# Moving batch two's preparation behind the first outputs of each group, on VectorE and TensorE

**Profile.** One profiled execution on the slowest core, in us unless ns is written; L12 is line 12 of the kernel. 1 busy time (PEld: TensorE's weight loads), 2 busy tenths in 40 slices (PEclk: granted clock), 3 DMA queues, 4 the chain that ended last, 5 costly groups with the idle time before them and its releaser, 6 DMA issues.

```text
span 669.9 us, 10601 instructions; the slowest of 8 cores (665.9 to 669.9 us)
## 1 busy us (share of the span) xinstructions
PE 644.0 (96%) x3280; PEld 307.6 (46%) x3280; DVE 313.5 (47%) x673; ACT 382.6 (57%) x550; POOL 189.5 (28%) x170
## 2 busy tenths in 40 slices
PE   1899999969999999999999999999999999999998
PEld 1555544434444444444445544444444444444443
DVE  4775474762664285437434444553270335126131
ACT  4889647770588178537822344578157618815750
POOL 1047994002400510250034667100330050033001
PEclk9999999979999999999999999999999999999999
DMA  8847999143541545155233000000340051034003
GB/s 234 304 57 113 182 223 177 40 155 126 173 143 63 169 152 175 46 186 187 95 113 139 1 1 2 0 1 1 99 153 1 12 201 39 1 96 156 1 7 120
DMA packets 25269, 69.42 MB, mean 104 GB/s; under 512 B 2688, under 2 KB 7808, under 8 KB 25216
## 3 DMA queue, kind: packets, MB, share of 16 engines
q1 hardware_dynamic: 12384, 43.02, 19.8%
q0 software_dynamic: 12688, 25.69, 16.0%
q10 hardware_dynamic: 144, 0.03, 0.0%
HBM read 61.40 MB, written 16.78 MB: 117 GB/s over the span
## 4 chain that ended last, share of the span: by engine, by line
PE 91%; DVE 3%; issue 2%; DMA 2%; ACT 1%; DVEq 0%; ACTq 0%; SPq 0%
PE s L317 17%; PE s L400 17%; PE s L346 16%; PE s L386 15%; PE q L354 15%; PE s L393 4%; PE s L329 4%; PE tb L280 2%; DMA stage<-x 2%; DVE bnout L476 1%; DVE stage L591 1%; ACT xT L715 1%; PE q L293 1%; DVE bnout L477 1%; PE tb L338 1%
## 5 line engine op out<-in xcount | busy, mean ns | idle before, releaser
L867 ACT ACTIVATE hb<-s,fb1c 128x512 bf16<-128x512 f32 x256 | 172.6, 690 | 99.0 <-PE s L346 98.9
L354 PE MATMUL q<-hb,u2sb 128*128 128x512 bf16 x512 | 148.5, 379 | 0.0
L346 PE MATMUL s<-pT,v1sb 128*128 128x512 bf16 x512 | 148.4, 379 | 0.0
L317 PE MATMUL s<-xT 128*128 128x512 bf16 (+3 forms) x640 | 121.5, 350 | 1.1 <-ACT xT L715 0.8
L972 POOL DMA_DIRECT2D out<-stage x31 | 17.8, 573 | 351.6 <-DVE stage L617 348.9
L400 PE MATMUL s<-w2sb,cf 128*128 128x512 bf16 x512 | 117.2, 379 | 0.0
L386 PE MATMUL s<-w2sb,xT 128*128 128x512 bf16 x512 | 117.0, 379 | 0.0
L617 DVE TENSOR_TENSOR stage<-s,stage 128x512 f32<-128x512 f32 x64 | 42.0, 688 | 126.5 <-PE s L400 126.5
L963 POOL TENSOR_TENSOR stage<-stage,b2b 128x1024 f32<-128x1024 f32 x32 | 76.1, 2379 | 54.8 <-DMA stage<-x 38.8
L317 PEld LDWEIGHTS s<-xT 128*128 128x128 bf16 x640 | 60.0, 99 | 58.5 <-issue 1.8
L900 POOL TENSOR_TENSOR cf<-cf,scaled 128x512 f32<-128x512 f32 (+2 forms) x72 | 79.3, 1120 | 25.8 <-ACT scaled L759 25.2
(11 more groups left out here) (74 smaller groups left out, 462.2 us busy)
## 6 DMA issues: line engine op xcount, KB each, us to landing
stage<-x SPq DMA_DIRECT2D x80, 512.0 KB, 4.1
out<-stage POOLq DMA_DIRECT2D x31, 512.0 KB, 3.0
w2sb<-W POOLq DMA_DIRECT2D x8, 512.0 KB, 24.2
v1sb<-V POOLq DMA_DIRECT2D x4, 512.0 KB, 6.2
u2sb<-U POOLq DMA_DIRECT2D x4, 512.0 KB, 12.5
b2b<-b SPq DMA_DIRECT2D x1, 512.0 KB, 12.3
u1sb<-U POOLq DMA_DIRECT2D x1, 512.0 KB, 5.9
v2sb<-V POOLq DMA_DIRECT2D x1, 512.0 KB, 26.1
```

The source lines that it names most:

```text
L317: ins = e.matmul(sbank[bank][:, 0:w], own[:, dc * 512 + s_ * 128:dc * 512 + (s_ + 1) * 128], other[:, dc * 512:dc * 512 + w], start=(dc == ...
L346: ins = e.matmul(sbank[bank][:, :], v1sb[:, rc * 4096 + fc * 128:rc * 4096 + (fc + 1) * 128], pT[t][:, rc * 512:(rc + 1) * 512], start=(rc ...
L354: ins = e.matmul(qbank[rc][:, :], u2sb[:, fc * 256 + rc * 128:fc * 256 + (rc + 1) * 128], hbf[fc % 4][:, :], start=(fc == 0), stop=(fc == 31))
L867: e.activation(out=hbf[fc % 4][:, :], in_=sbank[bank][:, :], func=AFT.Gelu_apprx_tanh, bias=fb1c[:, fc:fc + 1]).then_inc(s_free[bank], 1)
```

**Starting point.**

- median of 2 runs: 669.87 us (669.33 to 670.41)
- the profiled execution's own time: 671.41 us
- span in the profile, slowest core: 669.9 us (cores: 665.9 to 669.9 us)
- TensorE matmul busy: 644.0 us, 96%
- VectorE busy: 313.5 us, 47%
- ScalarE busy: 382.6 us, 57%
- GpSimd busy: 189.5 us, 28%
- mean granted clock of TensorE: 0.994 to 0.997 by core
- share of the chain that ended last: PE 91%, DVE 3%, issue 2%, DMA 2%, ACT 1%

**Reference program.**

```python
def reference(x, W1, b1, W2, U1, V1, fb1, U2, V2, b2):      # x: 16 x 2048 x 1024, float32
    xn = layernorm(x)
    normed = xn * rsqrt(maximum(sum(xn * xn, -1), 1e-12))
    sim = einsum('bnd,bmd->bnm', normed, normed)
    counter = softplus(sum(relu(sim), -1) @ W1 + b1)          # W1: 1 x 1024
    attn = concatenate([xn, counter], -1) @ W2                # W2: 2048 x 1024
    H = gelu((xn @ U1) @ V1 + fb1)                            # ranks: 256, 4096 hidden
    return x + attn + (H @ U2) @ V2 + b2
```

**Modification.** Nothing is computed differently and no instruction is added or left out; four orders change, all in batch one's groups.

- On TensorE the transposes of the first two tiles (`4t`, `4t+1`) move from ahead of the rank products to behind the third tile-and-a-half, that is ahead of the last half tile of outputs; those of the last two (`4t+2`, `4t+3`) move to the end of the group, both behind the last half tile.
- On VectorE `qT`, `soft_out` and the first two output tiles come ahead of `column_math` and of the first two `normalise`.
- The last two `normalise` are behind the third output tile, and the fourth output tile behind them.
- In the first group alone the statistics of tiles 2 and 3 come behind the copy to `qT`.

```diff
--- before.py
+++ after.py
@@ -407,9 +407,6 @@
             first = [(i, h) for i in (4 * t, 4 * t + 1) for h in range(2)]
             for i, h in first:
                 out_tokens(b, t, i, h)
-            if b == 0:
-                transposes(1, 4 * t)
-                transposes(1, 4 * t + 1)
             e.wait_ge(qc_done[0], 4 * b + t + 1)
             e.wait_ge(qc_done[1], 4 * b + t + 1)
             for i, h in first:
@@ -423,8 +420,9 @@
                     out_tokens(b, t, i, h)
                     out_ranks(b, t, i, h)
                     out_counters(b, t, i, h, range(DC))
-                    if b == 0 and h == 0:
-                        transposes(1, i)
+                    if b == 0 and i == 4 * t + 3:
+                        transposes(1, 4 * t + 2 * h)
+                        transposes(1, 4 * t + 2 * h + 1)
             if b == 0:
                 r_rows(1, t)
 
@@ -692,20 +690,29 @@
                 for q in range(4):
                     soft_in(b, t, q)
                 if b == 0:
-                    for i in range(4 * t, 4 * t + 4):
-                        stats(1, i, i % 2, loads_before(i, False))
+                    stats(1, 4 * t, 0, loads_before(4 * t, False))
+                    stats(1, 4 * t + 1, 1, loads_before(4 * t + 1, False))
+                    if t > 0:
+                        stats(1, 4 * t + 2, 0, loads_before(4 * t + 2, False))
+                        stats(1, 4 * t + 3, 1, loads_before(4 * t + 3, False))
+                e.wait_ge(q_full[0], 4 * b + t + 1)
+                e.tensor_copy(qT[:, 0:512], qbank[0][:, :]).then_inc(qc_done[0], 1)
+                if b == 0 and t == 0:
+                    stats(1, 2, 0, loads_before(2, False))
+                    stats(1, 3, 1, loads_before(3, False))
+                for q in range(4):
+                    soft_out(b, t, q)
+                out_tile(b, 4 * t)
+                out_tile(b, 4 * t + 1)
+                if b == 0:
                     column_math(t)
                     normalise(4 * t)
                     normalise(4 * t + 1)
-                e.wait_ge(q_full[0], 4 * b + t + 1)
-                e.tensor_copy(qT[:, 0:512], qbank[0][:, :]).then_inc(qc_done[0], 1)
-                for q in range(4):
-                    soft_out(b, t, q)
+                out_tile(b, 4 * t + 2)
                 if b == 0:
                     normalise(4 * t + 2)
                     normalise(4 * t + 3)
-                for i in range(4 * t, 4 * t + 4):
-                    out_tile(b, i)
+                out_tile(b, 4 * t + 3)
 
     def scalar_program(e):
         def transposed(b, i):
```

**Predicted.** TensorE was taken to bound the kernel, busy for 96% of the span. From 669.9 us, 8.1 us gained in the first group and 2.3 us lost to ScalarE's copies gave 664.1 us, range 661.8 to 667.8 us.

**Outcome.** About level: a run takes 0.32% less time than it did.

| | before | changed |
|---|---|---|
| median | 670.31 us (13 runs) | 668.06 us (14 runs) |
| ratio to before | 1 | 0.9968, 95% interval 0.9959 to 0.9977 |
| span in the profile, slowest core | 669.9 us | 667.0 us |
| fastest core's span | 665.9 us | 662.3 us |
| mean granted clock of TensorE by core | 0.994 to 0.997 | 0.997 to 1.000 |

The kernel is faster by about 2.2 us, a quarter of the 8.1 us that the first group was to give. What it gained and lost can be read from the starts of two lines of TensorE's timeline: the first token product of an output group (L386) and its row of factors (L293).

The account below looks back on a forecast made before the run.

Parts of the forecast that it names:

- The gain in the first group: First output group: TensorE's 5.59 us wait ahead of the rank products and 2.5 us at low clock go, 8.1 us gained.
- The price of ScalarE's late copies: End of groups 0 to 2: TensorE waits about 0.8 us each for ScalarE's copies, row and first GELU, 2.3 us in all.
- the slack of VectorE's chain: Each group: column steps and two normalisations end some 8 us after first outputs, 3 us ahead of the transposes.
- the length of the column steps, 5.15 us: VectorE in each group: column steps counted at 5.15 us, followed by two normalisations at 1.5 us.
- its 3 us for the reloads: End of each group: the reload of the second pair of tiles ends about 3 us ahead of its transposes.
- The way to the other side: Last two normalisations about 3 us later; each group stalls some 3 us plus 2.5 us low clock, about 676 us; no separate chance.

**Why the prediction was wrong.**

**The gain in the first group was right.** TensorE's wait of 5.6 us for two normalised tiles ahead of the rank products, and the 2.5 us that the granted clock of 0.50 cost behind it, were to go, 8.1 us in all. Both went: on the core with the longest wait the group fell from 41.21 to 32.86 us, and on the slowest core of the changed kernel the granted clock over that stretch was 1.00. The 8.1 us were sized on that core; the cores' first groups took 39.5 to 41.2 us, so against 32.86 us they had 6.6 to 8.3 us to gain. With both new costs taken away the kernel gained 7.4 us (663.36 us against 670.73 us).

**The price of ScalarE's late copies was right.** The two copies of transposes ahead of the factors' copy and the first GELU were to cost 0.8 us in each of three groups. On cores that waited for nothing else the hidden stage grew from 28.07 to 28.86 us, three times 0.79 us or 2.4 us (2.3 us were forecast). With the copies moved between later GELUs the stages went back to 28.07 us.

**The step that failed is the slack of VectorE's chain.** The prediction said that the column steps and two normalisations end some 8 us after the first outputs, and that the reloads of the last two tiles (a tile is loaded a second time for its normalisation) end about 3 us ahead of their need, so that TensorE waits for no normalisation. On the slowest core TensorE's first counters ended at about 147.5 us and the normalisations at 157.7 us, 10.2 us later, and the last normalisation began only at 165.32 us, when TensorE had been ready for its transposes since about 164.3 us. The slack was clearly negative on half of the cores: TensorE waited 2.4 to 4.4 us in all there, and at most 1.2 us on the others. Together with ScalarE's copies the slowest core's stretch of batch one, from its first output group to the end of its last, took 222.0 us. The same core took 223.3 us before, and every core took 215.8 us with both costs removed: 6.2 us were given back of the 7.5 us that this core had to gain.

**The main cause is a collision of VectorE with GpSimd, on top of late reloads.** In the new order VectorE comes to its first column step just as GpSimd adds the bias to a residual tile. The step took 2.43 to 2.53 us instead of 0.17 us, in every group on every core, and ended with the addition. The Trainium skill says in "SBUF — State Buffer", section "SBUF: two separate sides", that VectorE, in operations of a 2-port mode or with two inputs in SBUF, and GpSimd share one pair of ports, that whichever starts first holds it for its whole instruction, and that the other fully blocks. With the blocking the trace agrees: on the slowest core the step ended at 151.37 us and the addition at 151.33 us. Its rule of the first start the trace doesn't bear out: by the records the step began first, 148.85 against 148.98 us, and was held all the same. Whether GpSimd had the ports before its record begins, no row shows. With the addition done one tile earlier the step took 0.16 us, the wait for the normalisations disappeared on seven cores and was 0.3 us on the eighth, and the ratio to before fell from 0.9969 to 0.9906. Of the 670.31 us before, 0.9906 is 664.0 us (663.0 to 665.1 us by its interval), where 664.1 us had been forecast. The first two normalisations then ended 7.9 us after the first counters, as forecast; the last reload landed 1.4 us ahead of its need on the slowest core, where 3 us had been counted. The prediction had taken the length of the column steps, 5.15 us, from a stretch of the kernel before in which GpSimd was idle, and moved it unchanged into one in which it isn't.

**The second part is the loads.** The prediction gave its 3 us for the reloads without counting other loads beside them. Where the change put the reloads, the first two residual loads of the next group follow in the same queue at once, since the stores that these wait for are already done. In the first group the last normalisation began 6.4 to 9.1 us after the first one, against 6.3 to 7.5 us before; on the slowest core 9.1 against 6.75 us. With the residual loads held back alone, the waits fell to at most 1.7 us a core, with none in the first two groups, and the time to 0.992 of before, while the column step still took 2.43 to 2.52 us. So the stalled step and the loads make the wait together, and either edit takes most of it away. The two overlap and aren't added up: with the addition moved the reloads were no quicker, but started soon enough. Why one core of each pair is regularly the late one wasn't tried; "HBM Reference", section "Specifications (TRN2)" of the Trainium skill says that the two cores of a domain share its bandwidth. Whether that is the reason no run here shows. What the traces show is one late core in each pair: 0, 3, 4 and 6 in the first profile of the changed kernel, 1, 3, 5 and 7 in the second, and in the first profile each reached its first output group 1.0 to 1.6 us after its neighbour.

**The way to the other side named the mechanism and gave it too little weight.** It said that reloads and additions might delay the last normalisations by about 3 us more than counted, and that every group would then stall for some 3 us and run at the low clock again, to about 676 us. Its sum doesn't hold together: a delay of 3 us only uses up the 3 us of slack that the forecast had counted, and four times 3 and 2.5 us, 22 us on top of the forecast's 664.1 us, make 686 us; 676 us holds the stalls alone. In the first group of the slowest core the column step brought 2.3 us and the reloads 2.4 us more than before, and against those 3 us of slack TensorE was left with a wait of 1.87 us. The low clock came back in one place only of that trace. On one of the eight cores two waits of 1.30 and 0.68 us stood close together in the second group, the granted clock behind them was 0.50, and some 1.3 us were lost; that core's span was 666.9 us against 667.0 us of the slowest.

**The orders of groups 1 to 3 had nothing to gain.** No wait stood there before. With the new orders in the first group alone the kernel took 664.2 us, 0.9891 of before, as good as the 0.9888 with both costs removed in all groups.

**What to carry to other kernels.**

A wait that is found in one turn of a loop is best cured in that turn: here the same order in the other turns removed nothing and moved work to where its slack was unknown, which cost some 5 us. When a chain is moved in time, its length must be taken again at the new place: look at what GpSimd does in the same microseconds, and which loads stand in the queue beside its own. Where the metric is the slowest of several cores, count the slack on the late ones; four of the eight cores met the forecast here, and it was the other four that set the time.

**What the runs showed of the hardware.**

A VectorE instruction on four elements per partition can take 2.5 us when an addition of GpSimd on 128x1024 elements runs. Not every VectorE instruction is held up. On core 6 of the changed kernel, ahead of the next group, VectorE's timeline reads:

```profile
164.98 1.28 DVE L615 TENSOR_TENSOR stage<-s,stage 128x512 f32<-128x512 f32 x2
166.18 4.89 DVE L589 TENSOR_SCALAR stage<-bc,w1c,b1c 128x512 f32<-128x512 f32 x2
```

The two scaled copies (L589), both operands in SBUF, took 4.89 us where they take 0.99 us in the kernel before; the additions of an output tile (L615), one operand of which lies in PSUM, took 1.28 us for the two though GpSimd's addition began at 165.52 us, and none of this core's 64 took more than 0.69 us. That the order of GpSimd's additions, an engine busy for 28% of the span and absent from the chain that ended last, was worth some 4 us was not expected.

The kernel before had a row of the same kind already, behind its first output group, where GpSimd's addition ran from 176.05 to 178.42 us; a cast that takes 0.69 us elsewhere took 3.07 us:

```profile
175.91 3.07 DVE L594 CAST stage<-stage 128x1024 bf16<-128x1024 f32 x1
```

In the kernel before the granted clock was 0.50 for 5.1 us behind a wait of 5.59 us. In the changed kernel it stayed at 1.00 behind a wait of 1.87 us on core 4, and fell to 0.50 behind waits of 1.30 and 0.68 us in a row on core 6.
